# A graph-attention layer on one core: stores and fetches of gathered rows regrouped, and the edge order of two engines changed

### What is the reference?

```python
h = relu(layernorm(x))
def layer(x, src, tgt, edge_attr, ...):            # called with x = h
    n1 = layernorm(x) * g1 + be1
    q, k, v = (n1 @ W + b).reshape(n, 2, 64)       # for Wq, Wk, Wv
    e = (edge_attr @ We).reshape(-1, 2, 64)
    alpha = sum(q[tgt] * (k[src] + e), -1) / 8
    ex = exp(alpha - segment_max(alpha, tgt)[tgt])
    a = ex / (segment_sum(ex, tgt)[tgt] + 1e-8)
    agg = segment_sum(a * (v[src] + e), tgt)
    out = agg.reshape(n, 128) @ Wp + bp + x
    return gelu(layernorm(out) @ W1 + b1) @ W2 + b2 + out   # layernorm with g2, be2
out = x + layer(h, src, dst, edge_attr, ...)
```

### What was edited?

GpSimd's stores of gathered blocks go to SP, two blocks to a store, at fixed places of SP's list: after every second node block, then after the steps listed in `keep_at`, with the loops of SP's list unrolled. `G` has four blocks; a gather waits only at every second block. GpSimd fetches rows two blocks at a time and scatters 16 columns after it. The index tables are loaded as 112, 15 and 1 partitions, the source table first, and gathers of sources wait for it alone. `nmean` has two buffers, and ScalarE's list of an edge step has another order. The long scan of 1024 elements is cut into four of 256. The weights are prepared later in VectorE's list.

```diff
         dnm = [sb(f"dnm{i}", [P, NT]) for i in range(2)]
 
 
-        GR = 3
-        G = [sb(f"G{i}", [P, XT, C]) for i in range(GR)]
+        GR = 4
+        G = sb("G", [P, GR * XT, C])
         X = [sb(f"X{i}", [P, XT, C]) for i in range(2)]
         XD = [sb(f"XD{i}", [P, ET, C]) for i in range(2)]
...
         xst = sb("xst", [P, XT, 3])
         yst = sb("yst", [P, XT, 3])
         ost = sb("ost", [P, ET, 3])
-        nmean = sb("nmean", [P, XT])
+        nmean = [sb(f"nmean{i}", [P, XT]) for i in range(2)]
         varx = [sb(f"varx{i}", [P, XT]) for i in range(2)]
         vars_ = sb("vars_", [P, XT + ET])
         sd = sb("sd", [P, 4 * ET])
...
         stored = [sem(f"stored{c}") for c in range(NCH)]
 
         tabled = sem("tabled")
-        ends_listed = sem("ends_listed")
-        gathered = [sem(f"gathered{i}") for i in range(GR)]
+        srcs_listed, dsts_listed = sem("srcs_listed"), sem("dsts_listed")
+        gathered = [sem(f"gathered{i}") for i in range(2)]
         ends_stored = sem("ends_stored")
 
         ends_in = [sem(f"ends_in{i}") for i in range(2)]
...
-            def load_ends(b, par, first=False):
-                sp.wait_ge(ends_stored, 16 * b + 16)
+            def keep_pair(p):
+                a, z = 2 * p, min(2 * p + 2, B)
+                listed = sum(min(2 * q + 2, B) - 2 * q for q in range(p % 2, p + 1, 2))
+                sp.wait_ge(gathered[p % 2], 16 * XT * listed)
+                if p:
+                    sp.wait_ge(ends_stored, 16 * p)
+                g = a % GR * XT
+                sp.dma_start(ends[:, a * XT:z * XT, :], G[:, g:g + (z - a) * XT, :])\
+                  .then_inc(ends_stored, 16)
+
+            def load_ends(b, par, pair, first=False):
+                sp.wait_ge(ends_stored, 16 * pair + 16)
                 if not first:
                     sp.wait_ge(relued, 2 * b - 2)
                 sp.dma_start(X[par][:, :, :], ends[:, bass.ds(b * XT, XT), :])\
...
+            def table_rows(table, first, values, listed):
+                rows_pt = values[0:PF * EPP].rearrange("(p t) -> p t", t=EPP)
+                for a, z in ((0, ECUT), (ECUT, PF)):
+                    sp.dma_start(table[a:z, first:first + EPP], rows_pt[a:z]).then_inc(listed, 16)
+                sp.dma_start(table[PF:P, first:first + EL],
+                             values[PF * EPP:E].rearrange("(p t) -> p t", p=1)).then_inc(listed, 16)
+
             sp.wait_ge(pads_set, 1)
-            for table, values in ((srci, src), (dstg, dst)):
-                sp.dma_start(table[0:PF, 0:EPP], values[0:PF * EPP].rearrange("(p t) -> p t", t=EPP))\
-                  .then_inc(ends_listed, 16)
-                sp.dma_start(table[PF:P, 0:EL], values[PF * EPP:E].rearrange("(p t) -> p t", p=1))\
-                  .then_inc(ends_listed, 16)
-            sp.dma_start(dsti[0:PF, 1:EPP + 1], dst[0:PF * EPP].rearrange("(p t) -> p t", t=EPP))\
-              .then_inc(tables_in, 16)
-            sp.dma_start(dsti[PF:P, 1:EL + 1], dst[PF * EPP:E].rearrange("(p t) -> p t", p=1))\
-              .then_inc(tables_in, 16)
+            table_rows(srci, 0, src, srcs_listed)
+            table_rows(dstg, 0, dst, dsts_listed)
+            load_nodes(0)
+            sp.wait_ge(pads_set, 2)
+            table_rows(dsti, 1, dst, tables_in)
             dst_pt = dst[0:PF * EPP].rearrange("(p t) -> p t", t=EPP)
             with nc.allow_non_contiguous_dma(reason="one element per partition, once"):
-                sp.dma_start(dsti[1:P, 0:1], dst_pt[:, EPP - 1:EPP]).then_inc(tables_in, 16)
...
+                if d % 2:
+                    keep_pair(d // 2)
             store_nodes(NB - 4)
+            keep_pair(NODE_PAIRS - 2)
             for b in range(2):
-                load_ends(b, b, first=True)
+                load_ends(b, b, b // 2, first=True)
                 load_attributes(b, b, first=True)
             store_nodes(NB - 3)
             store_nodes(NB - 2)
+            keep_pair(NODE_PAIRS - 1)
             store_nodes(NB - 1, tail=True)
 
-            def step(s, par, x=True, ea=True, full=True, targets=True, rows=True, states=True):
+            def step(s, par, pair, x=True, ea=True, full=True, targets=True, rows=True,
+                     states=True):
                 if x:
-                    load_ends(s + 4, par)
+                    load_ends(s + 4, par, pair)
                 if ea:
                     load_attributes(s + 3, 1 - par, full)
...
@@ -442,22 +464,16 @@
                 if states:
                     store_states(s, par)
 
-            load_ends(2, 0)
+            load_ends(2, 0, 1)
             load_attributes(2, 0)
-            load_ends(3, 1)
-            step(0, 0, rows=False)
-            step(1, 1, rows=False)
-            CUT = FULL_EA - 3
-            with sp.Fori(1, CUT // 2) as k:
-                step(2 * k, 0)
-                step(2 * k + 1, 1)
-            for s in range(CUT // 2 * 2, CUT // 2 * 2 + 2):
-                step(s, s % 2, full=s + 3 < FULL_EA)
-            with sp.Fori(CUT // 2 + 1, (B - 5) // 2) as k:
-                step(2 * k, 0, full=False)
-                step(2 * k + 1, 1, full=False)
+            load_ends(3, 1, 1)
+            keep_at = {(7 * (p - NODE_PAIRS) + 2) // 3: p for p in range(NODE_PAIRS, NP)}
+            for s in range(B - 5):
+                step(s, s % 2, (s + 4) // 2, full=s + 3 < FULL_EA, rows=s >= 2)
+                if s in keep_at:
+                    keep_pair(keep_at[s])
             for s in range(B - 5, B + 2):
-                step(s, s % 2, x=s + 4 < B, ea=s + 3 < B, full=False, targets=s < B, states=s < B)
+                step(s, s % 2, (s + 4) // 2, x=s + 4 < B, ea=s + 3 < B, full=False, targets=s < B, states=s < B)
 
 
...
@@ -477,59 +493,53 @@
                       allow_small_or_imprecise_dtypes=True).then_inc(built, 1)
 
             def gather_block(b):
-                g = b % GR
-                if b >= GR:
-                    pool.wait_ge(ends_stored, 16 * (b - GR + 1))
                 for t in range(XT):
                     table, j = (srci, b * ET + t) if t < ET else (dstg, b * ET + t - ET)
+                    if b == 0 and t == 0:
+                        pool.wait_ge(srcs_listed, 3 * 16)
+                    if b == 0 and t == ET:
+                        pool.wait_ge(dsts_listed, 3 * 16)
                     pool.indirect_dma_start(
-                        G[g][:, t, :], None, x,
+                        G[:, b % GR * XT + t, :], None, x,
                         bass.IndirectOffsetOnAxis(ap=table[:, j:j + 1], axis=0))\
-                        .then_inc(gathered[g], 16)
-
-            def keep_block(b):
-                g = b % GR
-                pool.wait_ge(gathered[g], 16 * XT * (b // GR + 1))
-                if b:
-                    pool.wait_ge(ends_stored, 16 * b)
-                pool.dma_start(ends[:, b * XT:(b + 1) * XT, :], G[g][:, :, :])\
-                    .then_inc(ends_stored, 16)
-
-            pool.wait_ge(ends_listed, 4 * 16)
-            gather_block(0)
-            for b in range(1, B):
+                        .then_inc(gathered[b // 2 % 2], 16)
+
+            for b in range(B):
+                if b >= GR and b % 2 == 0:
+                    pool.wait_ge(ends_stored, 16 * (b // 2 - 1))
                 gather_block(b)
-                keep_block(b - 1)
-            keep_block(B - 1)
 
             for c in range(NCH):
                 pool.wait_ge(stored[c], 16 * (NB + 1))
-            pool.wait_ge(ends_stored, 16 * B)
+            pool.wait_ge(ends_stored, 16 * NP)
             pool.wait_ge(tabled, 1)
             last_row = pool.to_reg(N - 1)
 
-            def fetch_rows(b):
-                g = b % GR
-                pool.wait_ge(rows_stored, 16 * (b + 1))
-                if b >= GR:
-                    pool.wait_ge(scattered[g], 16 * ET * (b // GR))
-                pool.dma_start(G[g][:, 0:ET, :], edge_rows[:, b * ET:(b + 1) * ET, :])\
-                    .then_inc(rows_in[g], 16)
-
-            def scatter_block(b):
-                g = b % GR
-                pool.wait_ge(rows_in[g], 16 * (b // GR + 1))
-                for t in range(ET):
-                    j = b * ET + t
+            def pairs_size(p):
+                return min(2 * p + 2, B) - 2 * p
+
+            def fetch_rows(p):
+                g, n = p % GR, pairs_size(p)
+                pool.wait_ge(rows_stored, 16 * (2 * p + n))
+                if p >= GR:
+                    pool.wait_ge(scattered[g], 16 * 2 * ET * (p // GR))
+                pool.dma_start(G[:, g * XT:g * XT + n * ET, :],
+                               edge_rows[:, 2 * p * ET:(2 * p + n) * ET, :]).then_inc(rows_in[g], 16)
+
+            def scatter_rows(p):
+                g = p % GR
+                pool.wait_ge(rows_in[g], 16 * (p // GR + 1))
+                for t in range(pairs_size(p) * ET):
+                    j = 2 * p * ET + t
                     pool.indirect_dma_start(
```

(177 more changed lines are left out.)

### Where does the old version spend its time?

The page is one execution under the profiler, slowest core; times in us unless marked ns, Lnnn a source line. Parts: engine busy times, 40 slices in busy tenths (PEclk is TensorE's granted clock), DMA queues, the critical chain, the costliest instruction groups (busy, mean ns, idle before and its releaser), DMA issues.

```text
span 1692.3 us, 26860 instructions
## 1 busy us (share of the span) xinstructions
PE 1262.5 (75%) x6932; PEld 1014.2 (60%) x6932; DVE 1337.6 (79%) x4686; ACT 1127.5 (67%) x2805; POOL 1286.0 (76%) x1287
## 2 busy tenths in 40 slices
PE   0177877778787788888888888888888888887831
PEld 0144444444455677777777777777777777776720
DVE  2699999999998488778787877887877778878723
ACT  0388777788776566667777776667766767777621
POOL 4777777777777777777777777677777777777774
PEclk9999999998999777778787877778877888889875
DMA  2546555566555344444444444433333333333221
GB/s 56 123 118 181 154 151 150 156 161 181 151 135 155 91 119 128 118 129 130 130 129 129 127 119 129 137 125 116 123 122 116 122 117 121 121 116 108 88 78 30
DMA packets 105179, 210.99 MB, mean 125 GB/s; under 512 B 29226, under 2 KB 41487, under 8 KB 101987
## 3 DMA queue, kind: packets, MB, share of 16 engines
q1 hardware_dynamic: 56296, 136.41, 26.1%
q0 software_dynamic: 48816, 73.87, 16.8%
HBM read 110.55 MB, written 103.51 MB: 126 GB/s over the span
## 4 chain that ended last, share of the span: by engine, by line
POOL 73%; issue 23%; DMA 2%; DVE 1%; PE 0%; SPq 0%; ACT 0%; POOLq 0%; ACTq 0%; DVEq 0%
POOL G L485 47%; POOL out L524 22%; POOL ends L495 2%; POOL G L516 1%; DMA dstg<-in_dst 1%; DMA ends<-G 1%; DMA out<-G,scati 1%; DMA xf<-in_x,dstg 0%; DMA G<-edge_rows 0%; SPq L382 0%; PE v_ps L785 0%; ACT L954 0%; DVE DX L1353 0%; DVE frec L1354 0%; POOL DX L537 0%
## 5 line engine op out<-in xcount | busy, mean ns | idle before, releaser
L524 POOL DMA_INDIRECT out<-G,scati x392 | 424.5, 1083 | 121.2 <-issue 117.8
L485 POOL DMA_INDIRECT G<-in_x,srci x392 | 400.9, 1023 | 138.1 <-issue 118.7
L485 POOL DMA_INDIRECT G<-in_x,dstg x392 | 399.2, 1018 | 119.5 <-issue 119.5
L806 ACT ACTIVATE DO<-DX,dnm 128x64 f32<-128x64 f32 x800 | 195.6, 334 | 0.0
L734 PEld LDWEIGHTS res_ps<-wp,DO 128*128 128x128 f32 x784 | 167.1, 316 | 12.1 <-ACT DO L907 6.3
L734 PE MATMUL res_ps<-wp,DO 128*128 128x64 f32 x784 | 164.6, 400 | 0.2
L1056 DVE SCALAR_TENSOR_TENSOR DO<-DO,drs,bp_b 128x64 f32<-128x64 f32 x800 | 164.1, 279 | 0.0
L724 PE MATMUL tp<-ident,rec 128*128 128x128 f32 x196 | 44.2, 363 | 156.9 <-DVE rec L1267 156.9
L851 ACT ACTIVATE DO<-tp 65x512 f32<-65x512 f32 x98 | 58.1, 593 | 107.0 <-PE tp L583 106.9
L724 PEld LDWEIGHTS tp<-ident,rec 128*128 128x128 f32 x196 | 29.2, 202 | 166.1 <-issue 155.2
L1267 DVE TENSOR_TENSOR_SCAN rec<-factors,hid 128x1024 f32<-128x1024 f32 x49 | 112.3, 2292 | 16.4 <-ACT factors L867 9.8
(11 more groups left out here) (279 smaller groups left out, 3301.0 us busy)
## 6 DMA issues: line engine op xcount, KB each, us to landing
states<-rec SPq DMA_DIRECT2D x49, 528.0 KB
ends<-G POOLq DMA_DIRECT2D x49, 512.0 KB
X<-ends SPq DMA_DIRECT2D x49, 512.0 KB, 4.0
DX<-in_x SPq DMA_DIRECT2D x48, 512.0 KB, 6.9
out<-OUTS SPq DMA_DIRECT2D x96, 256.0 KB
XD<-ends SPq DMA_DIRECT2D x49, 256.0 KB, 3.1
edge_rows<-OUTE SPq DMA_DIRECT2D x49, 256.0 KB, 2.1
G<-edge_rows POOLq DMA_DIRECT2D x49, 256.0 KB, 3.0
```

The costliest lines, as they stand in the source:

```text
L485: pool.indirect_dma_start(G[g][:, t, :], None, x, bass.IndirectOffsetOnAxis(ap=table[:, j:j + 1], axis=0))\
L524: pool.indirect_dma_start(out, bass.IndirectOffsetOnAxis(ap=scati[:, j:j + 1], axis=0), G[g][:, t, :], None, bounds_check=last_row, oob_is ...
L806: ins = act.activation(DO[d % DR][:, t, :], DX[d % DR][:, t, :], ACT.Relu, bias=dnm[d % 2][:, t:t + 1])
```

### How fast was the old version?

| | before |
|---|---|
| median of 3 runs | 1688.87 us |
| profiled execution: its time, its span | 1694.05 us, 1692.3 us |
| busy: PE, PEld | 1262.5 us (75%), 1014.2 us (60%) |
| busy: DVE, ACT, POOL | 1337.6 us (79%), 1127.5 us (67%), 1286.0 us (76%) |
| chain that ended last, by engine | POOL 73%, issue 23%, DMA 2%, DVE 1% |
| granted TensorE clock, mean | 0.842 of full speed |
| stores of blocks by GpSimd (L495) | 49, 580 ns each |
| fetches of rows by GpSimd (L516) | 49, 597 ns each |
| window 1000 to 1400 us: PE, DVE, ACT, POOL busy | 328.83, 320.19, 279.52, 307.97 us |

### Faster or slower?

The kernel now needs 3.8% less time.

The changed kernel took 1624.62 us, the median of 4 runs (1614.2 to 1629.42), beside 1687.19 us for the kernel before on the same chip. The ratio, taken over all runs and not from the two medians, is 0.9618, 95% interval [0.9566, 0.967]; by the medians the changed kernel is 62.6 us faster.

The account below looks back on a forecast made before the run. GpSimd was taken to bound the kernel: nearly 80 us off its list gives about 1615 us if never held. Held by SP's last store, landed by 1100 us, then scatters, fetches and tail: about 1655 us, range 1610 to 1695.

Parts of the forecast that it names:

- The direction and the range: Whole kernel: faster with chance 0.77, within 0.5% 0.08, slower 0.15; 1655 us, range 1610 to 1695 us.
- GpSimd bounds the kernel from end to end, and the edges only have to be ahead: GpSimd's one list of 784 gathers, then 392 scatters, sets the time; the edge pipeline runs beside it.
- The time off GpSimd's list, nearly 80 us: GpSimd loses 49 stores (about 43 us), 24 of 49 fetches (about 21 us), some 15 us of table wait.
- The start: Before GpSimd's first gather: some 15 us of the 19.0 us wait for the index tables goes.
- SP holds GpSimd at its fixed places: GpSimd waits for SP's stores: some 15 us at the first pair; scatters wait for the last, after SP's step 28.
- The first wait: Pair 0 is stored about 105 us, GpSimd wants its buffer near 91 us: some 15 us given back.
- The step falls from 21.4 to 18.3 us: SP's edge step: second nmean buffer removes VectorE's 2.2 us wait, new order part of the 1.4 us for exponentials.
- The forecast of the slower side: Step stays at 20.5 us or more, TensorE or ScalarE taking the freed waits; kernel near 1720 us; slower chance 0.15.
- The last store landing near 1100 us: SP's last store of gathered rows: 28 steps of 18.3 us from 581 us, out at 1093 us, landed by 1100.
- From the landing to the end: After the last store: 392 scatters (545 us), 25 fetches (22 us), a few us of tail, less perhaps 15 us.

### Why was the prediction wrong in size, and what made the kernel faster?

The main cause: ScalarE's new order of the edge step and the four short scans, together. Put into the kernel before without any of the moved stores, fetches or tables, they took it to 1629.66 us, ratio 0.9657 [0.9622, 0.9691]; the whole change has 0.9618 [0.9566, 0.967], and the intervals overlap. Each of the two alone gave nothing: the scans 1.001 [0.9989, 1.0031], the order with two `nmean` buffers 1.0021 [1.0006, 1.0036]. The kernel before had two chains of nearly one length: GpSimd's list, and the edge steps, whose rows GpSimd scatters. The scans shortened the first by 64 us, and GpSimd then waited 63.3 us for edge rows. The order shortened the second by 166 us at its end, and GpSimd's list stayed.

The rest of the change (moved stores, paired fetches, tables, the later preparation of the weights) is not without effect. Beside the new order with the one long scan kept, it took the time from 1691.95 to 1650.81 us; beside the order and the short scans, only from 1629.66 to 1624.62 us, and with the last two stores at earlier places to 1591.47 us. By itself the rest was not put into the kernel before.

The step of the forecast's sum that failed is the time at which SP's last store of gathered rows lands: put at 1100 us, measured at 1075.2 us. That is 25 of the 27 us by which the profiled span, 1627.7 us, came out below 1655 us. The premise that failed is that the edge pipeline "only has to be ahead" of GpSimd's list.

**The direction and the range: right; the size: not.** Forecast was 1655 us with a range of 1610 to 1695 us; 1624.6 us lies in it. The gain was 62.6 us, not the 34 us forecast.

**GpSimd bounds the kernel from end to end, and the edges only have to be ahead: half right, and as a premise it failed.** The chain of waits of the kernel before says so (POOL and issue 96%), and its instructions do follow one another. But the forecast treated the edge pipeline as something that "only has to be ahead". The trace of the kernel before held the sign to the contrary. Here are SP's last two stores of edge rows, and GpSimd's fetch of the first of these two blocks:

```profile
1622.38 6.67 SPq L369 DMA_DIRECT2D edge_rows<-OUTE  x2
...
1640.09 0.59 POOL L516 DMA_DIRECT2D G<-edge_rows  x1
```

The edges were no more than 17.7 us ahead there. How far ahead a second chain is must be read, not assumed; with the scans alone nothing was left of the 64 us.

**The time off GpSimd's list, nearly 80 us: wrong in its parts.** The forecast gave each store its 0.58 us and a gap, 43 us in all. The timeline of the kernel before shows a store right behind a gather, with no second gap (start and duration in us, then the line):

```profile
1086.41 0.94 POOL L485 DMA_INDIRECT G<-in_x,dstg  x1 [0.30 <-issue]
1087.35 0.58 POOL L495 DMA_DIRECT2D ends<-G  x1
```

So the 49 stores cost their busy time, 28.4 us; the fetches gave 14.4 us and not 21. The start gave what was said: the first gather began at 4.75 us instead of 21.41 us. Together that is some 59 us. The largest term was hardly seen: four scans were given 15 us, for the scatters alone. The scatters shrank by 26.5 us, and the gathers, for which the forecast had nothing, by 41.2 us.

The scan's hold on GpSimd can be read directly. GpSimd's gathers from 640 to 1000 us, first in the kernel before, with a scan of 2292 ns per step:

```profile
L485 POOL DMA_INDIRECT G<-in_x,dstg x128: 940/945/2850, 640.8 to 993.5; - x128
L485 POOL DMA_INDIRECT G<-in_x,srci x125: 940/945/2972, 638.5 to 999.1; - x125
```

and then in the same kernel with only the scan cut into four; one short scan took 677 ns in the mean in the changed kernel (columns: minimum, median and maximum in ns):

```profile
L485 POOL DMA_INDIRECT G<-in_x,dstg x136: 940/944/1383, 639.9 to 999.2; - x136
L485 POOL DMA_INDIRECT G<-in_x,srci x136: 940/944/1432, 647.2 to 995.4; - x136
```

The median stays; the longest falls from 2972 to 1432 ns. The longest hold by the long scan is 2972 - 945 = 2027 ns, nearly the 2292 ns of the scan itself. Four short scans take longer together (VectorE is busy with them for 120.3 us in the changed kernel, and for 112.3 us with the long ones before), but the longest hold is then 1432 - 944 = 488 ns, less than one of them: GpSimd gets in between. The Trainium skill, page "SBUF — State Buffer", section "Who interferes with whom", says that a VectorE instruction with two SBUF inputs contends with a GpSimd instruction that reads SBUF, and that the pair of ports that the two share is an exclusive lock; by that rule the longest hold would fall with the length of one scan, and this trace agrees (2027 to 488 ns).

**SP holds GpSimd at its fixed places: right, and larger than forecast.** The first wait, for the store of the first pair of blocks, was forecast at 15 us and measured 12.7 us. For the last store the forecast had a time and no wait: GpSimd stood for 50.0 us until it had landed, and for 12.7 us more at stores between the two. All waits for SP's stores came to 75.4 us, while other waits of some 34 us went; the forecast had left some 40 us for being held, from 1615 to 1655 us. The profile of the changed kernel adds up: busy -110.1 us, waits for DMAs and other engines from 40.2 to 81.7 us, gaps of issue +1.5 us, together -67 us, against spans of 1692.3 and 1627.7 us, -64.6 us. So of 110.1 us of work less, 41.5 us came back as waits. That the waits matter, and are not slack, is shown by moving the last two stores up by one and two steps: 1591.47 us, 33 us less again.

**The step falls from 21.4 to 18.3 us: right in size (18.0 us), half right in the reason.** The forecast gave 2.2 us of it to the second `nmean` buffer. The changed kernel with ScalarE's old order has that buffer too, and its steps took 21.6 us: the wait had only moved to `factors`, 2.25 us a step. So the buffer alone does not remove the waits; the order without the second buffer was not run. With the old order the changed kernel took 1731.72 us, so at the old pace of the steps the fixed places make the change slower than the kernel before. The forecast of the slower side had named that way (the step stays long, about 1720 us).

**The last store landing near 1100 us: mis-sized by 25 us, the term that made the time too high.** It went out at 1070.36 us and landed at 1075.2 us, by its row in the chain of waits of the changed kernel (start and duration in us):

```profile
1070.36 4.81 DMA ends<-G
```

Of the 25 us, 15 are the start: the forecast let the edges begin at 581 us, 20 us earlier than before, and they began 35 us earlier, at 565.80 us. Another 8 us are 28 steps of 18.0 instead of 18.3 us. From the landing to the end the forecast had 555 us and the span 552.5 us. That this fits so well is in part luck: the scatters with their gaps took 520.3 us against 530, the fetches 17.0 us against 22, and all the rest some 15 us where a few were forecast.

The start was undersized, and the trace of the kernel before held signs of it. Among the loads of 127 partitions, three DMAs took SP 7.88, 7.81 and 7.50 us to issue. VectorE's table work waited 25.20 us for the last of them, and now 7.88 us. Two rows of VectorE's timeline, before and after:

```profile
31.10 0.39 DVE L988 CAST dstf<-dsti 128x394 f32<-128x394 int32 x1 [25.20 <-DMA dsti<-in_dst]
```

```profile
13.77 0.37 DVE L1004 CAST dstf<-dsti 128x394 f32<-128x394 int32 x1 [7.88 <-DMA dsti<-in_dst]
```

That is 17 us. About as much again comes, by the timeline, from the constants, whose loads followed those tables in SP's list: VectorE's first work on them began at 47.60 us before and at 24.41 us after. The first node statistics stood behind that work before, and began at 60.34 us; now they come ahead of it and begin at 20.23 us. Neither the tables nor the later preparation of the weights was run by itself, so the shares stay open, and so does whether it was the 127 that made the loads slow. The Trainium skill, page "DMA: Bandwidth & Descriptors", section "Why a DMA increments its semaphore by 16 and not by 1", states that a DMA runs on the largest number of engines up to 16 that divides the slowest dimension of both its sides, so 127 partitions go to one engine; the trace agrees in that 23 to 27 GB/s moved from 6 to 22 us of the kernel before, with the mean busy share of the 16 DMA engines under a tenth, and 180 GB/s from 3 to 4 us of the changed kernel, with six tenths, when only its loads by 112 partitions and fewer had been issued.

### What carries over to other kernels?

When one engine has nearly the whole chain of waits, ask how far ahead the second chain is before pricing what comes off the first: here two parts that alone left the time as it was (ratios 1.001 and 1.0021) gave 0.9657 together. A long instruction of VectorE can be priced at another engine's list: read the longest, not the median, of GpSimd's instructions beside it. A transfer put at a fixed place of another engine's list costs nothing only if that place comes up in time; its waits should be priced by that engine's pace, and here the last place counted most, with 50.0 of 75.4 us.

### What did the runs show of the hardware beyond that?

TensorE's granted clock in the edge steps went from 0.80 to 0.95 of full speed (windows 1000 to 1400 us), that is, from a mix of its two levels, 1.2 and 2.4 GHz, to nearly all of the upper one, with the same matmuls. Columns: busy us and instructions by engine, granted clock, DMA share, GB/s; first the kernel before, then the kernel after.

```profile
1000.00:1400.00 400.00, 328.83 (x1966) 293.44 (x1965) 320.19 (x1025) 279.52 (x652) 307.97 (x297) 0.80 0.39 123
```

```profile
1000.00:1400.00 400.00, 344.89 (x2373) 287.92 (x2373) 383.63 (x1295) 327.50 (x783) 267.68 (x267) 0.95 0.42 136
```

A matmul took 328.83/1966 = 167 ns and then 345/2373 = 145 ns. With the old order of ScalarE in the changed kernel the clock was 0.81 again in these 400 us. From 700 to 1000 us TensorE there stood 49.0/14 = 3.5 us a step before the transposes that follow the scan; in the changed kernel that wait is 4.8 us in the whole stretch. So the denser step also got a faster TensorE. How much of the shorter step is due to that was not separated; VectorE, busy for 383.63 of 400 us, fills nearly the whole step now.
